# First attention's score products over all 32 rows of a row group, with zeros in the free rows

### What does this kernel compute?

```python
def _L0_attn_ref(x, Wq, bq, Wk, bk, Wv, bv, Wo, bo):
    ...
    q = proj(Wq, bq)
    k = proj(Wk, bk)
    v = proj(Wv, bv)
    scale = 1.0 / np.sqrt(Dh).astype(np.float32)
    energy = jnp.einsum('bhsd,bhtd->bhst', q, k) * scale
    attn = jax.nn.softmax(energy, axis=-1)
    out = jnp.einsum('bhst,bhtd->bhsd', attn, v)
    out = out.transpose(0, 2, 1, 3).reshape(B, S, D)
    return out @ Wo.T + bo
```

### What was edited?

The score products take all 32 rows of a row group, where before they took 8 (natural) and 9 (transposed). The rows that q, k and the maxima don't fill are zeroed in qp and kp before the data comes: chunk 0 by GpSimd (qp) and VectorE (kp) at the start, chunk 1 by ScalarE after its first activation, chunks 2 and 3 by GpSimd after its front work. The DMA that writes the row of ones is split in two, each behind the zeros of its half, and waits for them; the array of ones has a place of its own. Two semaphores are merged into others and one wait of ScalarE falls away.

```diff
@@ -48,7 +48,7 @@
 QB = 16
 W1B = W1 // QB
 LN_UNROLL = 8
-ARENA = 29696
+ARENA = 30208
 VW = H * (DH + 1)
 MAGIC = 1.5 * 2.0 ** 23
 
@@ -130,8 +130,8 @@
         mx_T = [r.take(TPB * P) for _ in range(2)]
         den = r.take(2 * H)
         modr = r.take(5 * P)
+        ones_t = r.take(512)
         modr_t = [prob[i][:, 0:2 * P] for i in range(2)]
-        ones_t = prob[2]
         STACKS_AT, STACKS_END = 7168, 15360
 
         r = Region()
@@ -331,10 +331,18 @@
                                    scale=modc[:, L, CA, ds(b, 1)]).then_inc(s["bank_free"], 1)
 
 
-        l0 = sems("l0", "stat fold root xn tr hT ones ones_row v_one qk_mm qk_sb v_mm v_sb nat_mm nat_read "
-                  "t_mm exp pv o_read misc_mm misc_read den y_added biased row_mm row_copy row_done row_stored "
+        moe = sems("moe", "zero zeroed weights consts h_ready hT_bank hT logit_mm router onehot count_mm "
+                   "pos expert score scaled scattered up_mm up_read sh_silu sh_act down_mm sh_out "
+                   "tA_mm slot_T gu_mm silu act tB_mm ex_T y_mm y added")
+        moe["slot_in"] = [sem(f"moe_slot_in{p}") for p in range(4)]
+        moe["y_stored"] = [sem(f"moe_y_stored{p}") for p in range(2)]
+        moe["gathered"] = [sem(f"moe_gathered{p}") for p in range(2)]
+
+        l0 = sems("l0", "stat fold root xn tr hT ones v_one zero qk_mm qk_sb v_mm v_sb nat_mm nat_read "
+                  "t_mm exp pv o_read misc_mm misc_read den y_added biased row_copy row_done row_stored "
                   "rows_in")
         l0["loaded"] = [sem(f"l0_loaded{c}") for c in range(NCHUNK)]
+        l0["ones_row"] = [sem(f"l0_ones_row{n}") for n in range(2)]
         l0["rows"] = [[sem(f"l0_rows{f}{p}") for p in range(2)] for f in range(2)]
         NAT_BANK = [ps[:, i, :] for i in range(3)]
         T_BANK = [ps[:, 3 + i, :] for i in range(3)]
@@ -376,9 +384,14 @@
             sp.dma_start(brow[:], brow_in.unsqueeze(0).to_broadcast([P, 2, P])).then_inc(s_in["brow"], 16)
             x_chunk(2)
             x_chunk(3)
-            sp.wait_ge(l0["ones"], 1)
-            sp.dma_start(kp[DH:P:32, :, :, :].rearrange("p c g t -> p (c g) t"),
-                         ones_t[0:4, :].unsqueeze(1).to_broadcast([4, 4 * NCHUNK, 512])).then_inc(l0["ones_row"], 16)
+
+        def sp_ones(sp, n):
+            s = l0
+            if n == 0:
+                sp.wait_ge(s["ones"], 1)
+            sp.wait_ge(s["zero"], 4 * n + 4)
+            sp.dma_start(kp[DH:P:32, 2 * n:2 * n + 2, :, :].rearrange("p c g t -> p (c g) t"),
+                         ones_t[0:4, :].unsqueeze(1).to_broadcast([4, 8, 512])).then_inc(s["ones_row"][n], 16)
 
         def sp_output_weights(sp):
 
@@ -416,10 +429,12 @@
               .then_inc(l0["rows_in"], 16)
 
         def sp_attention(sp):
+            sp_ones(sp, 0)
             sp_heads(sp, 0)
             sp_heads(sp, 1)
             sp_mod_rows_out(sp)
             sp_rows(sp, 0, 0)
+            sp_ones(sp, 1)
             sp_heads(sp, 2)
             for b in range(NB):
                 sp_rows(sp, b, 1)
@@ -451,6 +466,7 @@
 
         def pool_front(pool):
             s = l0
+            pool.memset(qp[:, 0], 0.0).then_inc(s["zero"], 1)
             pool.memset(ones_t, 1.0).then_inc(s["ones"], 1)
             pool.wait_ge(s_half, 1)
             for c in range(NCHUNK):
@@ -460,6 +476,10 @@
             pool.memset(v_lo[:, :, :, DH:DH + 1], 1.0).then_inc(s["v_one"], 1)
             pool.memset(v_hi[:, :, :, 16 + DH:17 + DH], 1.0).then_inc(s["v_one"], 1)
             pool.memset(v_hi[:, :, :, 0:16], 0.0).then_inc(s["v_one"], 1)
+            pool.wait_ge(s["zero"], 4)
+            for c in (2, 3):
+                for padded in (qp, kp):
+                    pool.memset(padded[:, c], 0.0).then_inc(s["zero"], 1)
 
         def pool_attention(pool):
             s = l0
@@ -535,6 +555,7 @@
                                                 ALU.add)
                 ins.then_inc(s["v_sb"], 1)
 
+            dve.memset(kp[:, 0], 0.0).then_inc(s["zero"], 1)
             moments(0)
             mod_columns()
             normal(0)
@@ -564,7 +585,7 @@
             def mod_rows():
                 pe.wait_ge(s_in["wmod_rows"], 16)
                 pe.matmul(ps_pv[0:NB, :], sc[:, 0, :], wmod[:, 0, 2:6, :].rearrange("p k e -> p (k e)"),
-                          start=True, stop=True).then_inc(s["row_mm"], 1)
+                          start=True, stop=True).then_inc(mod[0]["col_mm"], 1)
 
             def transposed(c):
                 pe.wait_ge(s["xn"], 4 * c + 4)
@@ -631,9 +652,12 @@
                                    bias=bcol[:, side:side + 1]).then_inc(s["qk_sb"], 1)
 
             act_mod_silu(act)
+            act.wait_ge(moe["zero"], 1)
+            for padded in (qp, kp):
+                act.activation(padded[:, 1], zeros[:].unsqueeze(1).to_broadcast([P, 4, 512]), ACT.Copy).then_inc(s["zero"], 1)
             act.wait_ge(mod[0]["col_done"], 2)
             modulate(0)
-            act.wait_ge(s["row_mm"], 1)
+            act.wait_ge(mod[0]["col_mm"], 2)
             act.activation(modr[0:NB, 0:4 * P], ps_pv[0:NB, :], ACT.Copy).then_inc(s["row_copy"], 1)
             act.wait_ge(s_in["bias"], 16)
             qk_out(0)
@@ -651,8 +675,8 @@
             g, r_ = GROUPS[gi], NAT_ROWS[j]
             at = SEQ * (b % 2)
             return pe.matmul(NAT_BANK[(4 * group + j) % 3][:, qt * SEQ:(qt + 1) * SEQ],
-                             qp[32 * r_:32 * r_ + DH, b // 2, g, at + qt * P:at + (qt + 1) * P],
-                             kp[32 * r_:32 * r_ + DH, b // 2, g, at:at + SEQ], start=True, stop=True)
+                             qp[32 * r_:32 * r_ + 32, b // 2, g, at + qt * P:at + (qt + 1) * P],
+                             kp[32 * r_:32 * r_ + 32, b // 2, g, at:at + SEQ], start=True, stop=True)
 
         def t_unit(pe, group, r_, kt):
 
@@ -660,8 +684,8 @@
             g = GROUPS[gi]
             at = SEQ * (b % 2)
             return pe.matmul(T_BANK[(4 * group + r_) % 3][:, kt * SEQ:(kt + 1) * SEQ],
-                             kp[32 * r_:32 * r_ + DH + 1, b // 2, g, at + kt * P:at + (kt + 1) * P],
-                             qp[32 * r_:32 * r_ + DH + 1, b // 2, g, at:at + SEQ], start=True, stop=True)
+                             kp[32 * r_:32 * r_ + 32, b // 2, g, at + kt * P:at + (kt + 1) * P],
+                             qp[32 * r_:32 * r_ + 32, b // 2, g, at:at + SEQ], start=True, stop=True)
 
         def pe_nat_wait(pe, group, j):
 
@@ -763,11 +787,13 @@
                     pe_max_T(pe, 0, 0)
                 pe_scores(pe, gi - 4, 1)
             pe.wait_ge(s["qk_sb"], 2 * NCHUNK)
-            pe.wait_ge(s["ones_row"], 16)
+            pe.wait_ge(s["ones_row"][0], 16)
             pe.wait_ge(s["v_one"], 3)
             for b in range(NB):
                 for gi in range(4):
                     group = 4 * b + gi
+                    if group == 16:
+                        pe.wait_ge(s["ones_row"][1], 16)
                     pe_scores(pe, group, 0)
                     pe_scores(pe, group, 1)
                     if gi == 0:
@@ -879,7 +905,6 @@
         def act_attention(act):
             s = l0
             act_max_out(act, 0, 0)
-            act.wait_ge(s["ones_row"], 16)
             act.wait_ge(s["row_stored"], 16)
             for b in range(NB):
                 for gi in range(4):
@@ -1987,12 +2005,12 @@
         @block.gpsimd
         def _(pool):
             pool.memset(half[:], -0.5).then_inc(s_half, 1)
+            pool.memset(zeros[:], 0.0).then_inc(moe["zero"], 1)
             pool.memset(ident[:], 0.0).then_inc(s_id, 1)
             pool.wait_ge(s_id, 1)
             pool.affine_select(out=ident[:], in_=ident[:], compare_op=ALU.not_equal, fill=1.0, base=0,
                                pattern=[[-1, P]], channel_multiplier=1).then_inc(s_id, 1)
             pool_front(pool)
-            pool.memset(zeros[:], 0.0).then_inc(moe["zero"], 1)
             pool_attention(pool)
             pool_ln_root(pool, ln[1])
             pool.wait_ge(l0["misc_read"], MISC["wo", NB - 1, 0] + 1)
```

More of the change, by code:

```diff
@@ L896, in act_attention @@
             act_oT_out(act, NB - 1)
[L899 to L904, removed]
         def dve_ln_half(dve, s, ready, i):
```

### What does the profiler show before the change?

The page is one execution under the profiler, slowest core; times in us unless marked ns, Lnnn a source line. Parts: engine busy times, 40 slices in busy tenths (PEclk is TensorE's granted clock), DMA queues, the critical chain, the costliest instruction groups (busy, mean ns, idle before and its releaser), DMA issues.

```text
span 622.3 us, 10813 instructions
## 1 busy us (share of the span) xinstructions
PE 487.7 (78%) x4190; PEld 309.1 (50%) x4191; DVE 305.9 (49%) x621; ACT 218.7 (35%) x409; POOL 110.0 (18%) x127
## 2 busy tenths in 40 slices
PE   5789999999999999881995987744367996276775
PEld 2455555555555555431663566533135765144554
DVE  6464344433445343015346344494535775368862
ACT  3213333333334333330431222113233453456642
POOL 2200200000000000003004600086100001335541
PEclk9855556665566655565987999957568998589976
DMA  4503710100001010501000133211000000000000
GB/s 127 65 18 47 180 35 2 35 21 17 29 8 35 3 43 2 185 19 54 1 1 22 63 89 106 61 38 30 0 2 4 4 3 2 1 0 10 17 18 25
DMA packets 22386, 22.11 MB, mean 36 GB/s; under 512 B 2428, under 2 KB 17276, under 8 KB 22340
## 3 DMA queue, kind: packets, MB, share of 16 engines
q1 hardware_dynamic: 21316, 19.36, 12.0%
q0 software_dynamic: 1024, 2.10, 1.2%
HBM read 12.78 MB, written 6.31 MB: 31 GB/s over the span
## 4 chain that ended last, share of the span: by engine, by line
PE 61%; DVE 13%; ACT 9%; issue 5%; POOL 5%; SPq 4%; DMA 2%; DVEq 1%; ACTq 0%; POOLq 0%
PE ps L662 14%; PE ps L712 8%; PE ps L653 8%; PE ps L1087 4%; POOL arena L1046 3%; PE ps L1232 3%; PE ps L1079 2%; PE ps L1401 2%; SPq L389 2%; PE ps L1760 2%; SPq L396 2%; PE ps L751 1%; POOL lnt L294 1%; ACT arena L1495 1%; DMA arena<-arena 1%
## 5 line engine op out<-in xcount | busy, mean ns | idle before, releaser
L662 PE MATMUL ps<-arena 9*128 9x256 f32 x512 | 138.4, 615 | 5.7 <-ACT arena L865 5.4
L653 PE MATMUL ps<-arena 8*128 8x256 f32 x512 | 140.5, 617 | 1.6 <-DVE arena L803 1.6
L803 DVE TENSOR_REDUCE arena<-ps 128x2 f32<-128x512 f32 x128 | 85.3, 690 | 107.0 <-PE ps L653 104.0
L865 ACT ACTIVATE arena<-ps 128x512 f32<-128x512 f32 x128 | 72.2, 595 | 114.5 <-PE ps L662 113.1
L662 PEld LDWEIGHTS ps<-arena 9*128 9x128 f32 x512 | 89.2, 294 | 46.6 <-ACT arena L865 22.5
L653 PEld LDWEIGHTS ps<-arena 8*128 8x128 f32 x512 | 86.8, 293 | 10.2 <-DVE arena L803 5.2
L712 PE MATMUL ps<-arena 128*9 128x256 f32 (+1 forms) x512 | 58.9, 606 | 0.0
L475 POOL TENSOR_TENSOR x<-x,arena 128x256 f32<-128x256 f32 x8 | 5.8, 723 | 197.9 <-DVE arena L824 197.9
L1087 PE MATMUL ps<-hT,weights 128*128 128x512 f32 (+1 forms) x64 | 33.3, 658 | 0.0
L712 PEld LDWEIGHTS ps<-arena 128*9 128x9 f32 (+1 forms) x512 | 15.6, 128 | 27.8 <-issue 18.0
L1760 PE MATMUL ps<-wmod,arena 128*128 128x352 f32 x64 | 25.9, 557 | 4.4 <-ACT arena L1830 3.6
(11 more groups left out here) (259 smaller groups left out, 758.6 us busy)
## 6 DMA issues: line engine op xcount, KB each, us to landing
arena<-arena SPq DMA_DIRECT2D x32, 64.0 KB
bc<-mod_rows SPq DMA_DIRECT2D x1, 2048.0 KB, 11.1
weights<-in_wgu SPq DMA_DIRECT2D x4, 512.0 KB, 3.9
slots<-zeros SPq DMA_DIRECT2D x8, 256.0 KB, 6.0
arena<-slots SPq DMA_DIRECT2D x16, 128.0 KB, 2.2
slot_results<-arena SPq DMA_DIRECT2D x16, 128.0 KB, 1.9
x<-in_x SPq DMA_DIRECT2D x4, 256.0 KB, 4.7
weights<-in_wdn SPq DMA_DIRECT2D x2, 512.0 KB, 5.6
```

The source lines that it names most:

```text
L653: return pe.matmul(NAT_BANK[(4 * group + j) % 3][:, qt * SEQ:(qt + 1) * SEQ], qp[32 * r_:32 * r_ + DH, b // 2, g, at + qt * P:at + (qt + 1 ...
L662: return pe.matmul(T_BANK[(4 * group + r_) % 3][:, kt * SEQ:(kt + 1) * SEQ], kp[32 * r_:32 * r_ + DH + 1, b // 2, g, at + kt * P:at + (kt ...
L803: dve.tensor_reduce(by_head[:, :, NAT_ROWS[j], g2], NAT_BANK[fill % 3].rearrange("p (t k) -> p t k", t=TPB), AX_X, ALU.max).then_inc(s["na ...
L865: act.activation(prob[fill % 8], T_BANK[fill % 3], ACT.Exp, scale=SCALE).then_inc(s["exp"], 1)
```

### How long did it take before?

| | |
|---|---|
| median of 3 runs | 627.81 us (626.66 to 631.61) |
| profiled execution | 624.02 us, its span 622.3 us |
| first attention on TensorE, by the chain that ended last | from 47.8 us (first transposed product on it) to 281.4 us (last product with the output weights) |
| TensorE busy over the span | 487.7 us, 78% |
| VectorE, ScalarE, GpSimd busy | 305.9, 218.7, 110.0 us |
| mean granted TensorE clock over the span | 0.722 of full speed |

### Did it help?

New time over old: 0.8824, so faster.

The kernel after takes 556.22 us (median of 4 runs, 552.68 to 559.28) against 629.71 us before (626.66 to 634.9) beside it: a ratio of 0.8824, 95% interval 0.8739 to 0.8908. The profiled execution spans 553.4 us, 68.9 us less than the 622.3 us of before. Some executions of one kernel are 1.5 to 3% longer at a lower granted clock (the kernel before: from 622.07 us at 0.725 to 639.58 us at 0.697), and the ratios compare the faster ones.

What follows compares the result with a forecast made beforehand. TensorE was taken to bound the first attention, at half clock. Saving 86 us over 32 groups and perhaps 4 in natural products, less 2 for zeros and 6 in batch 1, gave about 82 saved: 546 us, 8 in 10 within 520 to 598.

Steps and rivals of the forecast that it cites:

- The main mechanism: First attention's score products: rows in use, zeros or not, decide whether TensorE's full clock is granted; 32 x 2.7 = 86 us saved.
- the gains counted for batch 0: First attention: batch 0's groups counted among all 32, each saving 2.7 us.
- the natural products that run alone: Natural score products ahead of the first attention's groups: perhaps 4 us saved.
- The wider contraction: Score products over more rows: should cost no time itself, since they stream the same 256 columns.
- The cost of a group of four heads: First attention, all at full clock: 4.5 us per group, from about 7.2 us on average.
- 6 us for the maxima of batch 1: Batch 1 of the first attention: 6 us given back, its maxima queueing behind loads that SyncE issues in batch 0.
- The 2 us given back for the zeros in the front: Front, ahead of the scores: writing the zeros costs 2 us of the saving.

### Why was the prediction right?

The forecast was 546 us, from 520 to 598, with about 82 us saved; measured were 556.22 us, 73.5 us less than before. The main mechanism came out as forecast; the gains counted for batch 0 and for the natural products that run alone did not come.

**The main cause held.** The prediction took it that TensorE's clock goes by the rows in use, be they zeros or not. The kernel is 73.5 us faster because score products over all 32 rows of each row group hold TensorE's clock at 1.00, where with 8 and 9 rows it was 0.50 to 0.61. With the 8 and 9 rows put back, and everything else of the change kept, the kernel took 631.52 us, a ratio to before of 1.0033 (0.9967 to 1.0099), and the granted clock from 109 to 171 us fell to 0.63 and 0.56. With 16 rows it took 592.81 us, with the clock going between its two levels. That the added rows hold only zeros did not matter, which the prediction had called an assumption.

The Trainium skill ("TensorE: Matmul & The Clock Gate", "What's actually happening") describes two states of the clock, 1.2 and 2.4 GHz, and a gate that goes by how busy TensorE has been recently. The two levels agree with the trace (0.50 and 1.00). Read as the profile's busy time, the rule fails here: the kernel before was busy for 31.00 of 31.00 us at 0.50 from 140 to 171 us, and the kernel after for 29.26 us at 1.00.

**The wider contraction costs no pass time.** The prediction had said so from the 256 streamed columns. At the full clock a pass lasts 0.37 us with 9 rows and with 32. The Trainium skill ("TensorE: Matmul & The Clock Gate", "Why this matters for your kernels") says of small contractions that one of 32 rows takes the time of one of 128; no run here has the pair that it compares.

**The cost of a group of four heads was nearly right.** Forecast: 4.5 us, of it 2.9 for the scores with their waits, 1.1 for the value products, 0.5 for transposes. Measured in one group: 3.0 (118.46 to 121.47), 1.06 and the rest about 0.5; 4.59 in all. Over the 28 groups of batches 1 to 7 it is 4.83 us (135.33 / 28) against 7.37 before, 2.53 saved where 2.7 was forecast. (The prediction's average of 7.2 us before is 7.3 by the chain, 47.8 to 281.4 us over 32 groups.) TensorE still sets the pace, busy for 29.26 of 31 us from 140 to 171 us; VectorE has 19.52.

**What was mis-sized is batch 0.** The prediction counted 32 groups, so about 11 us (4 x 2.7) for batch 0, and gave back 6 us for the maxima of batch 1 that queue behind SyncE's loads. In fact batch 0 took 27.96 us before and 27.91 after: the queue took back everything. The mechanism was right. SyncE issued the needed transfer at 73.33 us in the kernel after and at 72.48 before, and batch 1 started 2.7 us behind it in both, whatever TensorE did. Batch 0 took 27.9 us too with 8 and 9 rows put back (47.78 to 75.67), with 16 rows (47.05 to 74.94), and with GpSimd's zeros for chunks 2 and 3 written later, where the clock rose at about 55 us in place of 62 and TensorE then waited 7.85 us for the maxima (46.41 to 74.31). With the loads of the output weights and of the modulation's rows issued ahead of the first maxima, batch 1 started at 69.75 us in place of 76.07, batch 0 took 21.9 us (47.81 to 69.75), and the kernel took 546.44 us.

**The smaller terms.** For the natural products that run alone ahead of the attention 4 us were forecast as gain. They gave 1.0, and not through the rows: with the 8 and 9 rows put back they took 14.81 us as with 32. TensorE waits there for VectorE's reductions (0.68 to 0.70 us each on the chain of waits), and the clock was 0.50 from 40 to 49 us in spite of the 32 rows. The 2 us given back for the zeros in the front came out as 2.0. VectorE's four normalising operations took 9.33 us while GpSimd wrote zeros, and 1.90 us with the zeros held back; the first score product then started at 31.60 us in place of 33.35. But in the kernel with 16 rows, with the zeros as early, it started at 31.71, so that the figure came out is in part luck: how much of the 2.0 us the zeros cost stays open.

What stays open: why the clock, at 1.00 from 32 to 38 us, fell to 0.50 and did not rise again before about 62 us. From 33 to 48 us only natural products run, on two of the four row groups at a time, and from 48 us all four are in use with gaps until 55. The order of the products alone doesn't settle it: with GpSimd's zeros later, and the same products, the clock rose at about 55 us, 8 to 9 us behind the first transposed product, where it was 14 to 15 us in the kernel after.

### What carries over to other kernels?

Where TensorE is busy all the time and the granted clock is still at half, look at how much of the array the products use, not at the busy share: here rows of zeros, which cost no pass time, took a stage from 7.4 to 4.8 us per group. Before counting such a gain for a whole stage, find the transfers that gate its batches: a batch that starts when a queue lets it start gains nothing, and a queue's order can be changed for little. Zeros written by GpSimd belong where VectorE isn't running operations like its normalising (four of them 9.33 us in place of 1.90). When they were written beside VectorE's reductions of the score banks, from 32.70 us on, a reduction still took 0.69 to 0.70 us.

### What did the runs show of the hardware that was not expected?

- The clock answered to the rows by degrees: over 109 to 140 us its mean was 0.63 with 8 and 9 rows, 0.76 with 16 and 1.00 with 32, and over 4 us stretches with 16 rows it was mostly at one of its two levels, 1.00 from 112 to 116 us and 0.50 from 124 to 128 us.
- VectorE's normalising operations, four of them 1.11 us in all by themselves, took 9.33 us beside GpSimd's memsets, four that lasted 7.03 us in all and one of 1.95 us ahead of them. Two of the operations lasted 8.58 and 8.76 us, from 17.3 and 17.6 us on: they were done only when the last of the five memsets was, at 25.98 us. The Trainium skill ("SBUF — State Buffer", "Who interferes with whom") describes a pair of ports that VectorE, in its two-port modes, and GpSimd take from each other for whole instructions; it names such operations (tensor_scalar) among those that can ask for it. The trace agrees: with the four memsets later the four operations took 1.90 us, still beside the one memset of 1.9 us, which the kernel before has too (2.82 us there).
